# Attention and expert layer on eight cores: x reloaded in float32 in each pass, tail steps in another order

**Profiler page.** How to read it: one execution, slowest core, us unless ns; L and a number is a source line. 1 busy time by engine, 2 the same in 40 slices (tenths; PEclk the granted TensorE clock), 3 DMA queues, 4 the chain that set the end, 5 groups by cost and what they waited for, 6 DMA issues and landing times.

```text
span 3177.5 us, 61560 instructions; the slowest of 8 cores (3167.4 to 3177.5 us)
## 1 busy us (share of the span) xinstructions
PE 2916.5 (92%) x20032; PEld 1554.8 (49%) x20032; DVE 2200.2 (69%) x4160; ACT 2105.7 (66%) x3858; POOL 118.1 (4%) x172
## 2 busy tenths in 40 slices
PE   4569999999999999999999999999999977988895
PEld 1225555555555555555555555555555533443442
DVE  0048878787878787878787878787878788334434
ACT  0147777777777777777777777777777776444545
POOL 0000000000000000000000000000000000000000
PEclk8789999999999999999999999999999999999997
DMA  9963434343434343434343434343433361722211
GB/s 176 208 179 110 135 112 136 111 135 111 136 111 130 110 130 110 130 110 130 110 130 110 130 110 130 110 130 111 129 111 110 110 113 43 152 58 60 60 47 67
DMA packets 94863, 368.92 MB, mean 116 GB/s; under 512 B 4576, under 2 KB 20960, under 8 KB 88672
## 3 DMA queue, kind: packets, MB, share of 16 engines
q0 software_dynamic: 70272, 314.62, 33.5%
q1 hardware_dynamic: 24288, 50.37, 4.7%
HBM read 385.98 MB, written 41.94 MB: 135 GB/s over the span
## 4 chain that ended last, share of the span: by engine, by line
PE 81%; DMA 6%; DVE 5%; ACT 4%; issue 4%; ACTq 0%; DVEq 0%; POOL 0%; POOLq 0%; SPq 0%
PE psP L329 30%; PE psQ L355 14%; PE psS L341 13%; PE psO L368 13%; PE psD L386 7%; DMA big<-xch 3%; DVE negm L617 3%; DMA xbf<-big 2%; PE psE L458 2%; PE psH L445 1%; PE psP L324 1%; ACT big L510 1%; ACT big L501 1%; DVE big L715 1%; DVE big L641 1%
## 5 line engine op out<-in xcount | busy, mean ns | idle before, releaser
L617 DVE TENSOR_REDUCE negm<-psS 128x1 f32<-128x1024 f32 x1024 | 1251.8, 1222 | 548.1 <-PE psS L341 547.2
L329 PE MATMUL psP<-big 128*128 128x512 bf16 x5120 | 1290.5, 383 | 109.0 <-DMA big<-xch 87.6
L510 ACT ACTIVATE big<-psS,negm 128x1024 bf16<-128x1024 f32 x768 | 857.2, 1116 | 482.6 <-DVE negm L617 481.3
L329 PEld LDWEIGHTS psP<-big 128*128 128x128 bf16 x5120 | 501.3, 99 | 711.3 <-issue 134.8
L341 PE MATMUL psS<-big 128*128 128x512 bf16 x2048 | 610.2, 380 | 0.7 <-ACT big L510 0.6
L368 PE MATMUL psO<-big 128*128 128x512 bf16 x2048 | 599.3, 379 | 0.0
L355 PEld LDWEIGHTS psQ<-identb,big 128*128 128x128 bf16 x6144 | 395.9, 98 | 257.3 <-issue 117.1
L355 PE MATMUL psQ<-identb,big 128*128 128x128 bf16 x6144 | 468.2, 219 | 44.5 <-ACT big L501 35.4
L501 ACT COPY big<-psQ 128x512 f32<-128x512 f32 x768 | 443.1, 577 | 12.3 <-PE psQ L355 12.1
L510 ACT ACTIVATE pb<-psS,negm 128x1024 bf16<-128x1024 f32 x256 | 285.3, 1115 | 183.1 <-DVE negm L617 182.7
L641 DVE TENSOR_SCALAR big<-big,gch 128x1024 bf16<-128x1024 bf16 x768 | 340.4, 486 | 0.0
(11 more groups left out here) (80 smaller groups left out, 1355.2 us busy)
## 6 DMA issues: line engine op xcount, KB each, us to landing
big<-xbf POOLq DMA_DIRECT2D x120, 2048.0 KB, 8.4
big<-wh POOLq DMA_DIRECT2D x15, 1536.0 KB, 17.0
big<-xch POOLq DMA_DIRECT2D x8, 2048.0 KB, 21.3
xbf<-big SPq DMA_DIRECT2D x8, 2048.0 KB, 21.4
adram<-ost SPq DMA_DIRECT2D x64, 128.0 KB, 3.6
big<-woch POOLq DMA_DIRECT2D x4, 2048.0 KB, 39.6
big<-adram SPq DMA_DIRECT2D x4, 2048.0 KB, 13.6
y<-big SPq DMA_DIRECT2D x8, 1024.0 KB, 4.3
```

The source lines that it names most:

```text
L329: mm = eng.matmul(bank, WB[hp % 2][:, m * 2048 + k * 128:m * 2048 + (k + 1) * 128], XB[t % 2][:, k * 512:(k + 1) * 512], start=(k == 0), s ...
L510: eng.activation(PB[R % 4][:, c * 1024:(c + 1) * 1024], psS[:, (s % 2) * 1024:(s % 2 + 1) * 1024], AF.Exp, bias=negm[:, b + c:b + c + 1], ...
L617: eng.reduce_max(negm[:, b + c:b + c + 1], psS[:, (s % 2) * 1024:(s % 2 + 1) * 1024], axis=AX.X, negate=True).then_inc(sM, 1)
```

**Old kernel.**

| what | before |
|---|---|
| median time | 3182.91 us (3181.81 to 3183.3) |
| profiled execution: its time, its span | 3179.07 us, 3177.5 us |
| TensorE (PE) busy | 2916.5 us, 92% |
| VectorE (DVE), ScalarE (ACT) busy | 69%, 66% |
| granted TensorE clock, all 8 cores | 0.972 to 0.975 |
| DMA share busy, 0 to 60 / 60 to 130 / 130 to 200 us | 0.98 / 0.99 / 0.95 |
| DMA share busy, 200 to 2700 us | 0.36 |
| PE busy and granted clock, 200 to 2700 us | 2429.32 of 2500 us, 1.00 |
| x load in bf16 (x120), 2048 KB, issue to landing | 8.4 us |
| x load in float32 (x8), 2048 KB written | 21.3 us |
| store of the bf16 copy (x8), 2048 KB | 21.4 us |
| weight load in float32 (x15), 1536 KB written | 17.0 us |

**Task.**

```python
# x: (4, 4096, 2048); used: 16 heads of 128 over 2048-token halves of queries per core
xq, xk, xv = x @ wq.T, x @ wk.T, x @ wv.T            # per head
probs = softmax(einsum('bqhd,bkhd->bhqk', xq, xk))    # over 4096 keys
x1 = layernorm(x + (probs @ xv) @ wo.T)
logits = x1 @ Wr.T + br                               # 8 experts
h = einsum('nd,erd->ner', x1, A)                      # rank 64
y = einsum('ner,eor->neo', h, B) / 64
out = layernorm(x1 + y[argmax expert] * max(softmax(logits)))
```

**Modification.** The bf16 copy in DRAM, its stores and the waits on them are gone; every pass loads x from the float32 input. In the tail the 50 units from 14 on are spread evenly over steps -1 to 13 (3 or 4 each) rather than 2 and then 4 each in steps -1 to 11. Within a step the order on TensorE is now: units, with `m_turned(j)` behind the second and, behind the third, the first two blocks of `expert_out(j)` and `x1_turned(j+1)`; then the other two blocks and `hidden(j+1)`. `route(j)` and `route_exp(j)` move from the end of step j-1 to the start of step j, and `x1_turned` runs one tile ahead, not two.

```diff
-            eng.wait_ge(sXS[t % 2], 16 * (t // 2))
             eng.dma_start(XB[t % 2][:, :], xch.ap()[t, :, :]).then_inc(sX[t % 2], 16)
...
-            for p in range(2):
-                eng.wait_ge(sXS[p], 64)
...
-                    eng.dma_start(XB[t % 2].rearrange("p (n f) -> p n f", n=4), x_scratch(t)).then_inc(sX[t % 2], 16)
+                    eng.dma_start(XB[t % 2][:, :], xch.ap()[t, :, :]).then_inc(sX[t % 2], 16)
...
-            for t in range(8):
-                eng.wait_ge(sX[t % 2], x_count(0, t))
-                eng.dma_start(x_scratch(t), XB[t % 2].rearrange("p (n f) -> p n f", n=4)).then_inc(sXS[t % 2], 16)
...
+    done_after = [NIN + -(-(64 - NIN) * (j + 2) // 15) for j in range(-1, 14)] + [64, 64]
+    def step_units(j):
+        return list(range(done_after[j] if j >= 0 else NIN, done_after[j + 1]))
-        return range(NIN, 16) if j < 0 else range(4 * (j + 4), 4 * (j + 5)) if j < 12 else []
...
 (TensorE)
-            x1_turned(0)
             for j in range(-1, 16):
-                ns = list(step_units(j))
-                for n in ns[0:1]:
+                ns = step_units(j)
+                if not ns and j < 15:
+                    x1_turned(j + 1)
+                for k, n in enumerate(ns):
                     for dc in range(16):
                         out_project(n, dc)
+                    if k == 1 and j >= 0:
+                        m_turned(j)
+                    if k == 2:
+                        if j >= 0:
+                            expert_out(j, 0)
+                        x1_turned(j + 1)
+                if not ns:
+                    m_turned(j)
+                    expert_out(j, 0)
                 if j >= 0:
-                    m_turned(j)
-                for n in ns[1:]:
-                    for dc in range(16):
-                        out_project(n, dc)
+                    expert_out(j, 2)
                 if j < 15:
                     hidden(j + 1)
-                if j < 14:
-                    x1_turned(j + 2)
-                if j >= 0:
-                    expert_out(j)
...
 (VectorE)
             for j in range(-1, 16):
+                if j >= 0:
+                    route(j)
                 for k, n in enumerate(ns):
                     add_residual(n)
...
+                    if k == 2:
+                        if j >= 0:
+                            for i in tile_done(j - 1):
+                                norm1(i)
+                            add_experts(j, 0)
...
-                if j < 15:
-                    route(j + 1)
                 if j >= 0:
-                    add_experts(j)
-                if j >= 12:
+                    add_experts(j, 2)
+                if j >= 1:
                     norm2(j - 1)
```

More of the change, by code:

```diff
@@ L40, in build_nc @@
     y = nc.dram_tensor("y", [NQ, D], F32, kind="ExternalOutput")
-    xbf = nc.dram_tensor("xbf", [8, 4, 128, 2048], BF16)
     adram = nc.dram_tensor("adram", [H, 128, NQ], BF16)
@@ L109, in build_nc @@
     sW0, sW = sem("w0"), [sem("wa"), sem("wb")]
-    sX, sXS = [sem("x0"), sem("x1")], [sem("xs0"), sem("xs1")]
+    sX = [sem("x0"), sem("x1")]
     sPJ, sPE = sem("proj"), sem("projev")
@@ L180, in build_nc, with tile_done @@
     IN_TILES = NIN // 4
-    flips = [("x", 0, 0), ("x", 0, 1), ("x", 1, 0), ("x", 1, 1)]
-    for i in range(16):
-        flips += [("m", i, 0)] + ([("x", i + 2, 0), ("x", i + 2, 1)] if i < 14 else [])
+    done_after = [NIN + -(-(64 - NIN) * (j + 2) // 15) for j in range(-1, 14)] + [64, 64]
+    def step_units(j):
+        return list(range(done_after[j] if j >= 0 else NIN, done_after[j + 1]))
+    def tile_done(j):
+        return [n // 4 for n in step_units(j) if n % 4 == 3]
+    flips = [("x", 0, 0), ("x", 0, 1)]
+    for j in range(16):
+        turns = [("m", j, 0)] + ([("x", j + 1, 0), ("x", j + 1, 1)] if j < 15 else [])
+        flips += turns if step_units(j) else turns[1:] + turns[:1]
     flip_no = {item: n for n, item in enumerate(flips)}
@@ L187, in build_nc @@
     for j in range(-1, 16):
-        sum_order += ([(j - 1, 1)] if j >= 1 else []) + ([(j + 4, 0)] if j < 12 else [])
+        sum_order += ([(j - 1, 1)] if j >= 1 else []) + [(i, 0) for i in tile_done(j)]
     sum_order += [(15, 1)]
     sum_no = {item: n for n, item in enumerate(sum_order)}
-    def step_units(j):
-        return range(NIN, 16) if j < 0 else range(4 * (j + 4), 4 * (j + 5)) if j < 12 else []
     AV_FIRST = [0, 0, 3] + [6 + 2 * i for i in range(14)]
@@ L198, in evac_count @@
         return (3 * (i // 4) + i % 4, i // 4 + 1)
-    def x_scratch(t):
-        return dap(xbf, t * 128 * 8192, [[2048, 128], [128 * 2048, 4], [1, 2048]])
     def x_count(hp, t):
@@ L447, in hidden, with expert_out @@
                 mm.then_inc(sH, 1)
[L449 to L453, removed]
+            def expert_out(i, first):
+                if first == 0:
+                    eng.wait_ge(sTXS, flip_no[("m", i, 0)] + 1)
+                    if i == 0:
+                        eng.wait_ge(sBT, 16)
+                for oc in range(first, first + 2):
                     yi = 4 * i + oc
@@ L590, in _ @@
                         root(i, 0)
-            x1_place(0)
             for j in range(-1, 16):
+                if j == 14:
+                    root(15, 0)
+                if j >= 0:
+                    route_exp(j)
+                if j >= 1:
+                    row_sums(j - 1, 1)
+                if j == 14:
+                    x1_place(15)
                 if j >= 0:
                     m_place(j)
[L596 to L599, removed]
+                    if j < 14:
+                        for i in tile_done(j - 1):
+                            root(i, 0)
                 if j >= 1:
                     root(j - 1, 1)
-                if j < 12:
-                    row_sums(j + 4, 0)
-                if j < 15:
-                    route_exp(j + 1)
                 if j < 14:
-                    x1_place(j + 2)
+                    x1_place(j + 1)
+                for i in tile_done(j):
+                    row_sums(i, 0)
             row_sums(15, 1)
@@ L717, in route, with add_experts @@
                 ts.then_inc(sMK, 1)
-            def add_experts(i):
-                for oc in range(4):
+            def add_experts(i, first):
+                for oc in range(first, first + 2):
                     yi = 4 * i + oc
@@ L749, in _ @@
             for j in range(-1, 16):
-                ns = list(step_units(j))
+                ns = step_units(j)
+                if j == 14:
+                    variance(15, 0)
+                if j >= 0:
+                    route(j)
+                if j == 14:
+                    norm1(15)
                 for k, n in enumerate(ns):
@@ L753, in _ @@
                     if k == 1 and j >= 0:
-                        variance(j + 3, 0)
+                        for i in tile_done(j - 1):
+                            variance(i, 0)
                         if j >= 1:
                             variance(j - 1, 1)
[L757 to L760, removed]
-                if j >= 12:
-                    if j == 12:
-                        variance(15, 0)
+                    if k == 2:
+                        if j >= 0:
+                            for i in tile_done(j - 1):
+                                norm1(i)
+                            add_experts(j, 0)
+                if not ns:
                     variance(j - 1, 1)
-                    if j == 12:
-                        norm1(15)
-                if j < 15:
-                    route(j + 1)
+                    add_experts(j, 0)
                 if j >= 0:
-                    add_experts(j)
-                if j >= 12:
+                    add_experts(j, 2)
+                if j >= 1:
                     norm2(j - 1)
```

**Effect.** Run time went down by 3.7%.

| what | before | after |
|---|---|---|
| median time | 3182.80 us | 3065.64 us |
| ratio, 95% interval | | 0.9629 (0.961 to 0.9648) |
| profiled execution: its time, its span | 3179.07, 3177.5 us | 3065.71, 3064.2 us |
| PE busy | 2916.5 us, 92% | 2867.6 us, 94% |
| granted clock, all cores | 0.972 to 0.975 | 0.987 to 0.990 |

In some executions the cores of one die show a lower granted clock and the time is longer; the ratios here are of the others. The change is faster by 118 us by the ratio, 32 us more than the 86 us forecast. The last three rows of the table, from the two traces, place the gain: 41.5 us are won before the second pass; at the end of the attention 40.6 us of lead are left, so fifteen passes with float32 reloads cost 0.9 us more; the lead at the end is 113.3 us, so the tail gave 72.7 us.

What follows compares the result with a forecast made beforehand. TensorE, busy for 92% of the span, was taken to bound the kernel. 3183 - 48 (first pass) + 10 (passes 2 to 16) - 48 (tail) = 3097 us, range 3065 to 3150 us.

Steps and rivals of the forecast that it cites:

- the three stretches: First pass, passes 2 to 16 and tail: forecast as 48 us won, 10 us lost and some 48 us won.
- Tail: After attention: routing hidden behind units placed before the expert outputs, and fewer steps without units; some 48 us won.
- twelve steps at 4 to 5 us: Tail: gain per step from hiding the 3.80 us wait for VectorE and the lower clock behind it.
- the last four steps without units becoming two: Tail: stated beside the twelve steps within the some 48 us, with no size of its own.
- First pass: Removing the eight 2 MB stores that hold up loads lets the second pass start about 48 us earlier.
- 13 to 14 us were expected per chunk of x: First pass: without the stores, float32 chunks stay limited by the DMA engines at some 13 to 14 us each.
- Passes 2 to 16: Float32 reloads read twice the bytes but just fit the 15.2 us shortest gap; 10 us lost to small misses.
- The estimate of 14 us to landing: Passes 2 to 16: a float32 chunk takes some 12 us of transfer and an estimated 14 us to landing.
- The way to slower: Passes 2 to 16: reloads land in 20 us, four gaps in 15 passes miss by 4.8 us, 288 us; slower 0.10.

**Why the prediction missed.**

The forecast was 3097 us with a range of 3065 to 3150 us. The measured median, 3065.64 us, lies at its lowest edge, and the ratio of 0.9629 puts the time at 3064.8 us, just below it: 118 us of gain where 86 us were forecast. The direction held, and each of the three stretches changed for the reason given. The term that failed is the tail, which was mis-sized by some 25 us; the terms of the other two stretches were off too, but nearly cancelled.

**The main cause of the outcome is the tail, about 71 of 118 us, and in it TensorE's waits for VectorE and the low clock behind them.** With the new tail alone the kernel took 0.9777 of the time before, 70.9 us less; with the new x path alone 0.9875, 39.7 us less.

**Tail, forecast 48 us, measured 71 to 74 us: the failed step.** In the tail the last out-projection units (16 matmuls each) run beside the routing and the experts, and TensorE waited in each step while VectorE routed the next tile. The forecast priced twelve steps at 4 to 5 us and booked nothing for the last four steps without units becoming two. Both parts were too small.
- With the new order a step of four units went from 28.07 to 22.24 us, 5.8 us. Of this 3.8 us are TensorE's wait for VectorE, which the forecast had. Nearly all of the other 2 us is the clock: after the wait the granted clock is at its lower level, 1.2 GHz of 2.4 (0.53 from 2935.2 to 2938.7 us), and eight matmuls of the expert output take 3.43 us in place of 1.89 us, the unit behind them 3.80 in place of 3.62. In a kernel with the old tail, whose wait was filled by one unit's matmuls done twice, VectorE's delay stayed as it was and the kernel was 22.9 us faster than without the filling, though TensorE did 240 matmuls more. The rows read beforehand had 3.80 us and 1.54 us in them, 5.3 us; "4 to 5" rounded down what was in sight, and took the low end.
- Spreading the units evenly, which leaves two steps without units and not four, gave 15 us more: with the new order but the old spread the tail took 362.0 us against 347.1 us in the change (the ratios, 0.9694 against 0.9629, would put it at 21 us). The new order is slower in a step without units (18 to 19 us, before 15.8 us), which the forecast did not see and which took some 12 us off the gain as long as there were four such steps. No kernel had the even spread with the old order, so how much of the 15 us hangs on the new order is open.
- Together: twelve times 5.8 us, less 12 us, plus 15 us is 73 us (the 12 and the 15 are differences between the lengths of whole tails). Across the tail TensorE's idle time fell by 46.2 us and its busy time, for the same work, by 26.5 us as the granted clock went from 0.89 to 0.95.

The Trainium skill, "TensorE: Matmul & The Clock Gate", section "HAM oscillation — how this bites in real kernels", describes a loop whose waits between groups of matmuls make each group start at the lower clock, and advises an order of the loop that keeps TensorE busy. The trace agrees: 3.43 us against 1.89 us for the same eight matmuls, once a step. That page's loop waits for DMA; here the wait was for VectorE.

**First pass, without the stores of the bf16 copy the second pass was to begin 48 us earlier; measured 41.5 us.** The stores were the cause: with the stores, and the waits of the loads on them, put back into the changed kernel and the copy read by nobody, 48.5 us of its gain were lost and the second pass began at 201.4 us and not 154.0 us. (In the kernel before it began at 195.6 us, as its first reload was bf16; so this test shows some 6 us more than the change could win.) The size of a chunk was a little off: 13 to 14 us were expected per chunk of x, while the last six took 14.8 us each (arrivals from 42.4 to 131.2 us) against 20.3 us before (44.2 to 166.1 us). That the stores cost by the DMA engines' time is shown for 21.5 us, the delay of the second pass when stores of the same size ran that no load waited for; how the rest splits is open. The Trainium skill, "DMA: Bandwidth & Descriptors", section "Issuing engines are not separate DMA queues", says that transfers begun by different engines run on the same 16 DMA engines and interleave. The runs agree: stores issued by SyncE slowed loads issued by GpSimd, whose landing went from a median of 17.0 us to 21.9 us when stores that no load waited for ran beside them (the last six x loads of the first pass).

**Passes 2 to 16, which reload x in float32: 10 us were forecast for it, 0.9 us measured.** The 0.9 us is no more than small: from the start of the second pass to the last store of attention outputs the slowest cores of the four kernels without the bf16 copy took 2563 to 2567 us, those of the two with bf16 reloads 2562 us and, at a granted clock of 0.83 early on, 2570 us. The estimate of 14 us to landing for a float32 chunk, from the float32 weight load's 9 us for three quarters of it, was good: the median is 13.6 us. The shortest gap between issues stayed 15.2 us, and TensorE waited 1.9 us for x in all. With the new tail, the kernel with the copy, its stores and its bf16 reads (0.9777) and that with the stores but float32 reads (0.9781) are level, although the second reads twice the bytes per reload. With the x path alone the net came to 39.7 us, near the 38 us of the two terms; that is luck, as the gain was put 6.5 us too high and the cost 9 us.

**The way to slower**, a rival that ended near 3375 us, wanted every float32 reload to land in 20 us and so to miss its 15.2 us gap, a figure taken from loads that ran beside stores. The reloads landed in 13.6 us (median); that figure was of a contended stretch and did not carry over.

The time fell past the low end of the range by well under a microsecond, if the ratio is taken. That end was near because the tail's terms were summed at their lowest, and the range left 32 us below the forecast against 53 us above it.

**What to carry to other kernels.**

Price a wait of TensorE as the wait plus what the matmuls behind it lose at the lower clock, read from the same group of matmuls at both speeds: here 3.8 us and 1.9 us. When work is moved to hide a latency, count the steps that have none of it: they became slower by 2 to 3 us each, and two such steps fewer were worth 15 us. A transfer of twice the bytes cost next to nothing here, as it landed inside the gap that it is given (13.6 us in 15.2 us), while eight stores whose copy nobody read cost 48 us in the one stretch where the DMA engines were full (0.95 to 0.99 busy).

**What the runs showed that was not expected.**

- Filling a wait with matmuls whose result is never used made a kernel 22.9 us faster (0.9803 against 0.9875).
- Waits of 0.24 to 0.7 us between groups of matmuls in the new tail left the clock alone: a half of the expert output behind a wait of 0.31 us took the full-speed 1.89 us. Behind 3.80 us it took 3.43 us.
- At twice the source bytes the x loads went from a DMA share of 0.36 to 0.61 in mid-kernel, a factor of 1.7, and from 8.4 to 13.6 us to landing, 1.6.
- Besides full and half clock the rows show a third value. With the new tail alone the slowest core was granted 0.81 from 215 to 260 us, with PE busy 44.0 of 45 us and 281 matmuls done; in the change it was 1.00 and 312 matmuls. From 300 us on it was 1.00 again. What ended it is not shown. The stretch from the second pass to the last store of attention outputs took 7.6 us longer there than in the kernel before, more than the 0.9 us that is read for the float32 reloads.
